# The masks of an attention layer, made by GpSimd in place of ScalarE

**Trace summary.** One profiled execution on the slowest core, in us unless ns is written; L12 is line 12 of the kernel. 1 busy time (PEld: TensorE's weight loads), 2 busy tenths in 40 slices (PEclk: granted clock), 3 DMA queues, 4 the chain that ended last, 5 costly groups with the idle time before them and its releaser, 6 DMA issues.

```text
span 1677.2 us, 19541 instructions
## 1 busy us (share of the span) xinstructions
PE 1507.6 (90%) x6845; PEld 1079.1 (64%) x6845; DVE 1235.7 (74%) x1403; ACT 1027.0 (61%) x947; POOL 2.1 (0%) x13
## 2 busy tenths in 40 slices
PE   1799999999999997259999999999999999999998
PEld 1455544444554444147778787877787887878887
DVE  4654135444444554899999999999999999999990
ACT  2232101111111112289999999999999999999994
POOL 0000000000000000000000000000000000000000
PEclk9899999999999999569999999999999999999999
DMA  7478688787877778115445554544455444444420
GB/s 256 154 254 296 240 313 310 305 308 308 310 305 295 281 292 314 65 49 178 160 157 167 179 180 163 172 159 156 156 175 175 156 157 175 174 156 159 173 68 10
DMA packets 111415, 338.04 MB, mean 202 GB/s; under 512 B 14480, under 2 KB 65296, under 8 KB 102160
## 3 DMA queue, kind: packets, MB, share of 16 engines
q1 hardware_dynamic: 79888, 312.36, 51.4%
q10 hardware_dynamic: 31488, 25.17, 4.6%
HBM read 321.77 MB, written 15.73 MB: 201 GB/s over the span
## 4 chain that ended last, share of the span: by engine, by line
PE 39%; DVE 28%; issue 28%; DMA 2%; ACT 1%; SPq 1%; DVEq 1%; ACTq 0%
PE psum L709 30%; DVE stage L1149 13%; DVE stage L1158 6%; DVE stage L1137 5%; PE psum L826 2%; PE psum L720 1%; DVE stage L1146 1%; DMA carry<-feats 1%; PE psum L686 1%; PE psum L817 1%; PE psum L735 1%; PE psum L744 1%; PE psum L738 1%; DVE fin L1184 1%; PE psum L695 1%
## 5 line engine op out<-in xcount | busy, mean ns | idle before, releaser
L826 PE MATMUL psum<-probT,feats 128*128 128x256 f32 x2304 | 559.6, 386 | 58.7 <-ACT probT L592 58.7
L826 PEld LDWEIGHTS psum<-probT,feats 128*128 128x128 f32 x2304 | 414.6, 190 | 132.1 <-ACT probT L592 85.6
L709 PE MATMUL psum<-ring_low,gated 128*128 128x512 f32 x864 | 381.8, 596 | 1.1 <-DVE gated L1011 1.1
L1158 DVE CUSTOM_DVE_ANT_0 stage<-stage,mask 128x3072 f32<-128x3072 f32 x96 | 322.4, 3358 | 18.0 <-DVE stage L1149 18.0
L817 PE MATMUL psum<-ident,stage 128*128 128x128 f32 x2304 | 300.4, 273 | 6.2 <-ACT stage L582 6.2
L592 ACT ACTIVATE probT<-psum 128x1024 f32<-128x1024 f32 x288 | 293.7, 1020 | 16.9 <-PE psum L817 16.9
L817 PEld LDWEIGHTS psum<-ident,stage 128*128 128x128 f32 x2304 | 267.2, 141 | 45.6 <-issue 12.5
L709 PEld LDWEIGHTS psum<-ring_low,gated 128*128 128x128 f32 x864 | 164.3, 191 | 194.3 <-issue 191.5
L582 ACT ACTIVATE stage<-stage,negmax 128x3072 f32<-128x3072 f32 x96 | 274.6, 2860 | 22.8 <-DVE negmax L1170 22.0
L572 ACT ACTIVATE mask<-stage,ones 128x3072 uint8<-128x3072 f32 x96 | 274.2, 2857 | 14.6 <-DMA stage<-in_adj_dram 13.2
L1137 DVE SCALAR_TENSOR_TENSOR stage<-r_row,s_col,stage 128x2048 f32<-128x2048 f32 x96 | 225.5, 2349 | 11.3 <-issue 5.9
(11 more groups left out here) (119 smaller groups left out, 827.4 us busy)
## 6 DMA issues: line engine op xcount, KB each, us to landing
ring_low<-in_adj_cols_dram SPq DMA_DIRECT2D x54, 2048.0 KB, 7.7
stage<-in_adj_dram SPq DMA_DIRECT2D x144, 768.0 KB, 5.6
ring_high<-in_adj_cols_dram SPq DMA_DIRECT2D x18, 2048.0 KB, 7.6
stage<-in_adj_dram SPq DMA_DIRECT2D x144, 256.0 KB, 3.1
scratch<-carry ACTq DMA_DIRECT2D x12, 768.0 KB, 8.1
carry<-scratch ACTq DMA_DIRECT2D x6, 1024.0 KB, 9.2
scratch<-in_x_dram SPq DMA_DIRECT2D x6, 512.0 KB, 6.4
carry<-feats ACTq DMA_DIRECT2D x6, 512.0 KB, 8.3
```

The lines of the kernel that those rows point to most:

```text
L709: mm = pe.matmul(acc0[g % 3], gated[:, c * CB + j, :], slot0[:, j, :], start=c == 0 and j == 0, stop=c == NC - 1 and j == CB - 1)
L826: mm = pe.matmul(acc1[qs], feats[:, blk, :], probT[v % 2][:, j * 2 * P:(j + 1) * 2 * P], start=blk == 0, stop=blk == NT - 1)
L1158: vec.tensor_tensor_reduce(half, half, mask[buf][:], 1.0, LOWEST, ALU.subtract, ALU.max, maxes[:, s, c:c + 1]).then_inc(half_max, 1)
```

**Old kernel.**

| | before |
|---|---|
| median of the runs | 1678.83 us |
| the profiled execution's own time | 1678.99 us |
| span of the profiled execution | 1677.2 us |
| TensorE (matmuls) busy | 1507.6 us (90%) |
| VectorE busy | 1235.7 us (74%) |
| ScalarE busy | 1027.0 us (61%) |
| GpSimd busy | 2.1 us (0%) |

**Task.**

```python
def _L1_gnn_ref(X, A, W, b, a_s, a_r):
    H = X @ W.T + b
    s = H @ a_s
    r = H @ a_r
    e = leaky_relu(A * s + A * r.T, negative_slope=0.2)
    masked = where(A > 0, e, NEG)
    att = softmax(masked, axis=1)
    return att @ H
```

**Patch.** The mask function moves from ScalarE's block to GpSimd's. GpSimd waits for the same load and the same `score_max`, and compares with zero in three instructions of 1024 columns each, each of which counts once on `mask_ready`; VectorE waits for three counts per half in place of one. GpSimd goes through the 96 halves in the order in which VectorE scores them, with nothing else in between; ScalarE's calls and the constant `ones` go away.

```diff
@@ gpsimd
+            def masks(n, k, c):
+                s = k % SLOTS1
+                pool.wait_ge(half_full[s][c], 16 * len(LOADS[c]) * (k // SLOTS1 + 1))
+                if n >= 2:
+                    pool.wait_ge(half_max, n - 1)
+                for h in range(3):
+                    here = slice(h * LW, (h + 1) * LW)
+                    pool.tensor_scalar(mask[n % 2][:, here], slot[s][:, c * HALF + h * LW:c * HALF + (h + 1) * LW], 0.0, None,
+                                       ALU.is_le).then_inc(mask_ready, 1)
+
+            for n, (k, c) in enumerate(((0, 0), (1, 0), (0, 1), (1, 1), *((k, c) for k in range(2, NT) for c in range(2)))):
+                masks(n, k, c)
@@ scalar
-            def masks(i, s, c):
-
-                i, s = at_slot(i, s)
-                n = nth(i, s, c)
-                act.wait_ge(half_full[s][c], 16 * len(LOADS[c]) * (i + 1))
-                if not (isinstance(n, int) and n < 2):
-                    act.wait_ge(half_max, n - 1)
-                buf = n % 2 if isinstance(n, int) else c
-                act.activation(mask[buf][:], slot[s][:, c * HALF:(c + 1) * HALF], ACT.Relu,
-                               scale=STEEP, bias=ones[:]).then_inc(mask_ready, 1)
-
...
-                    if ahead:
-                        masks(*ahead)
                     evacuate1(i, s - 2, base, start and s == 2)
...
@@ vector
-                vec.wait_ge(mask_ready, n + 1)
+                vec.wait_ge(mask_ready, 3 * (n + 1))
                 vec.scalar_tensor_tensor(slot[s][:, cols], r_row[:, cols], s_col[:, bass.ds(SLOTS1 * i + s, 1)],
                                          slot[s][:, cols], ALU.add, ALU.mult).then_inc(score_vec.sem, 1)
```

More of the change, by code:

```diff
@@ L30 @@
 UNIT = 2.0 ** -53
-STEEP = -3.0e38
 LOWEST = -3.0e38
@@ L158, in build @@
         pick_r = sb("pick_r", [P, 2, P], F32R)
-        ones = sb("ones", [P, 1])
         def tiles(a, n=GT):
@@ L235, in build @@
         ident_ready = sem("ident_ready")
-        noise_vec = Steps(sem("noise_vec"), ["eps_log", "eps_ln", "one", "clipped", "bias"])
+        noise_vec = Steps(sem("noise_vec"), ["eps_log", "eps_ln", "clipped", "bias"])
         noise_act = Steps(sem("noise_act"), ["log", "loglog"])
@@ L436, in _ @@
             act.preload_act_table_set(TABLES)
-            act.wait_ge(noise_vec.sem, noise_vec.at(0, "one"))
+            act.wait_ge(noise_vec.sem, noise_vec.at(0, "eps_ln"))
             def gumbel():
@@ L622, in _ @@
             relus(0, 0, 0)
-            masks(0, 0, 0)
             ln_square(epi_act, epi_vec, last, "out", dlt, sq)
             ln_seed(epi_act, epi_vec, last, "out", estat)
-            masks(0, 1, 0)
-            masks(0, 0, 1)
             square_next(last)
@@ L635, in _ @@
             act.wait_ge(heads_pe.sem, heads_pe.all(NG))
-            masks(0, 1, 1)
             relus(0, 1, 1)
             exps(0, 0, 0, True)
-            masks(0, 2, 0)
             relus(0, 2, 0)
@@ L907, in _ @@
             vec.memset(eps[:, 1:2], U_FLOOR).then_inc(noise_vec.sem, 1)
-            vec.memset(ones[:], 1.0).then_inc(noise_vec.sem, 1)
             def widen():
```

**Outcome.** The kernel now needs 10.3% more time.

The changed kernel takes 1851.62 us (four runs, 1851.28 to 1852.84) against 1678.71 us: the ratio is 1.1033, with a 95% interval of 1.1014 to 1.1052. It is slower by 173 us. The profiled execution has a span of 1849.6 us, 172.4 us more than before.

A forecast was written before the change was run, and what follows sets the result against it. VectorE was taken to bound the kernel; collisions with GpSimd's steps, 1.9 us a half times 96, about 180 us, less 5 to 10 us of ScalarE's relief, gave 1850 us, range 1668 to 1950.

The forecast's parts named there:

- VectorE sets the pace, and relief of ScalarE is worth 5 to 10 us: Second layer: VectorE, busy 192.71 of 200 us, keeps all its work; taking 274 us off ScalarE gains only 5 to 10 us.
- A step takes 0.9 to 1.6 us, likeliest 1.1: Each of GpSimd's 288 mask steps of 1024 columns, estimated from a memset and a select; 3.3 us a half.
- The steps collide with the three instructions that read two operands from SBUF, and not with the one that has an operand in PSUM: GpSimd steps reading SBUF collide with VectorE's lines 1137, 1149, 1158; only line 1146 can hide a step, 1.2 us.
- The two take turns for the whole length of a step, 1.9 us a half: GpSimd and VectorE block each other: 3.3 - 1.2 behind line 1146 - 0.2 in a gap, about 180 us over 96 halves.
- The masks stay ahead of need, since 3.3 us fit in 9.3 us: GpSimd's masks need 3.3 us a half, which fits in VectorE's 9.3 us if nothing collides.
- The sum, 1850 us: Whole kernel: about 180 us of collisions less ScalarE's relief gives about 1850 us; slower had chance 0.78.
- The price of a step: The estimated length of one GpSimd mask step of 1024 columns: 0.9 to 1.6 us, likeliest 1.1.
- the rule of turns: A two-SBUF-input VectorE instruction and a GpSimd instruction reading SBUF each block the other for its whole length; 1.9 us a half.

**Why the prediction was right, and in which of its steps it was not.**

The measured outcome, 173 us slower, has two causes of about equal size, both shown by runs in which the other was absent. First, GpSimd's comparisons hold up VectorE's instructions with two SBUF inputs: with the masks left on ScalarE and the same comparisons run beside them for nobody, the kernel took 1772.39 us, 94 us more. Second, the masks come too late, because a GpSimd mask is so long: with GpSimd reading nothing, so that nothing was stretched, but with steps as long as an undisturbed comparison, it took 1772.98 us, again 94 us more. In the changed kernel they show as 80.7 us more busy time on VectorE and 93.7 us more idle time before its first instruction on a half. The first is 13 us less than when the comparisons ran for nobody: from 800 to 1760 us 41 of the 82 first instructions began while no comparison was under way, and kept their length, where with the comparisons for nobody none of 86 began so. With a mask of 2.85 us on GpSimd that reads nothing, the same order of work took 1676.31 us, so the move itself costs nothing.

- **VectorE sets the pace, and relief of ScalarE is worth 5 to 10 us.** The first part held: in every run the change of the time is the change of VectorE's busy time and waits. The relief was sized too high: about 2.5 us, with an interval that reaches to zero. ScalarE's 274 us of masks came out of an engine that was nearly full and yet waited on VectorE; before, VectorE had waited for a mask of ScalarE's only once, 3.5 us.
- **A step takes 0.9 to 1.6 us, likeliest 1.1.** This was wrong. A comparison of 128x1024 floats into bytes took 2.74 us beside an idle VectorE and 3.55 us on average in the changed kernel. The estimate came from fills and a select of 128 and 256 columns, and a comparison that reads floats costs more a column than either; even a fill of 1024 bytes took 951 ns.
- **The steps collide with the three instructions that read two operands from SBUF, and not with the one that has an operand in PSUM.** The collision was there, as forecast, and the instruction with a PSUM operand kept its 1274 ns. The Trainium skill, "SBUF — State Buffer", section "Who interferes with whom", says that such an instruction contends with a GpSimd instruction that reads SBUF and not with one that only writes it. The trace agrees with both: comparisons stretched 3358 ns to 3891 ns, and fills that kept GpSimd busy for 974.2 us, against 1016.5, left it at 3359 ns.
- **The two take turns for the whole length of a step, 1.9 us a half.** The size of this term was wrong in both its parts. A step does stand still until VectorE's instruction is over: in the changed kernel, from 800 to 1760 us, all 204 steps that began under one ended 2.62 to 2.64 us after it. But VectorE's instruction is late by at most some 0.8 us, not by a whole step, and only where it begins just after a step got going; the third of the three (line 1141), which always began 1.1 us after, was never late in the changed kernel. It is the moment and not the instruction that counts: with four mask buffers in place of two, 7 of 83 of these third instructions began 0.2 to 0.6 us after a step got going, and they were 0.3 to 0.7 us late. The Trainium skill, "SBUF — State Buffer", section "Summary: rules for kernel authors", has the one who comes second blocked until the other's instruction has finished; here the measurement decides, and it shows that for GpSimd and not for VectorE. So contention on VectorE cost 0.79 us a half from 800 us on (230 ns on the first instruction, 560 ns on the last), not 1.9.
- **The masks stay ahead of need, since 3.3 us fit in 9.3 us.** This failed, for both numbers. A mask took 10.7 us on average in the changed kernel from 800 to 1760 us, and VectorE's four stretched instructions on a half 10.05 us, so with two buffers GpSimd could not keep ahead: 26 waits of VectorE (54.3 us) were for masks that had themselves been held until VectorE freed their buffer. And the length of a half is not all that counts. Once for each pair of row tiles a half lands late: 15 waits (39.8 us) were for masks that began as their half landed, 8.2 to 9.6 us before VectorE was free, and took 10.8 to 12.2 us. In the run with fills of undisturbed length, where VectorE was not stretched, the half landed 5.05 us before VectorE was free at such a place, a mask took 8.12 us, and all waits for masks came to 78.1 us. In the changed kernel they came to 103.9 us. Letting VectorE start after two thirds of a mask, the thirds in another order and nothing else changed, took them to 21.2 us and the time to 1793.43 us.
- **The sum, 1850 us.** It fell on the measured time because one term too large made up for one that was missing: 1.9 us a half were forecast for contention alone, and 0.79 us of contention and 1.15 us of waiting (94.1 us over the 82 halves from 800 to 1760 us) were measured. The price of a step and the rule of turns erred against each other too: with the 2.74 us that a step takes undisturbed, the same sum gives 8.2 - 1.2 - 0.2 = 6.8 us a half, some 650 us in all, and a kernel of about 2320 us. The direction and the collision were read rightly; the closeness of the number is luck.

**What to carry to other kernels.**

Before work moves to an engine that looks idle, compare its length there with the lead that its input has over the consumer at the tightest place, not with the average period: 8 us of work in a 9 us period still cost 78 us of waiting here with nothing stretched, since the input came 5 us ahead. Count the collision separately: GpSimd instructions that read SBUF beside VectorE instructions with two SBUF inputs cost VectorE time even if nobody waits for them, 94 us here. And relief of an engine that is full but does not set the pace was worth next to nothing here, 2.5 us for 274 us of masks.

**What the runs showed of the hardware.**

GpSimd's comparison ran at 2.7 ns a column (2.74 us for 1024), three times a fill (845 ns for 896 columns of floats), and a fill of 1024 bytes took 951 ns, no less than one of 960 floats at 896 ns. Contention between the two engines was lopsided: GpSimd lost the whole rest of VectorE's instruction, up to 2.1 us, and VectorE at most some 0.8 us a step. That GpSimd keeps the way to SBUF only for the first part of a step would fit this, but no run looked inside a step. Four mask buffers in place of two gained only 20 us: VectorE's idle time before its first instruction fell by 35.5 us, down to the waits that the loads leave, but its instructions, which met more comparisons, became 16.0 us longer in all.
